# Twelve more warming matmuls in a two-layer conditioned transformer on eight cores

## The chip, the cores and the metric

The kernel runs as one program on eight NeuronCores of one Trainium2 chip. Cores 0 to 3 lie on one die, cores 4 to 7 on the other. The cores exchange nothing: each computes 256 of the 512 tokens of one of four sequences. The metric is the device time of the slowest core in microseconds (us). TensorE (PE) multiplies matrices, VectorE (DVE), ScalarE (ACT) and GpSimd (POOL) do the elementwise work, and SyncE (SP) issues the DMAs. The profile also lists the clock that TensorE was granted: 1.00 is 2.4 GHz, 0.50 is 1.2 GHz.

## The reference

Two transformer layers with 256 channels and 16 heads of 16, each with its norms scaled and shifted by vectors that come from a conditioning vector:

```
# layer 0
g1, g2, s1, s2, sh1, sh2 = split(silu(cond) @ ada_w.T + ada_b, 6)
h = layernorm(x) * (1 + s1) + sh1
x = x + (attention(rope(qkv(h))) @ proj_w.T + proj_b) * g1
h2 = layernorm(x) * (1 + s2) + sh2
x = x + (gelu(h2 @ fc1_w.T + fc1_b) @ fc2_w.T + fc2_b) * g2
# layer 1; the "net" is the two-step tp
tp = swiglu(cond @ w_t1 + b_t1) @ w_t2 + b_t2
shift1, scale1, shift2, scale2 = split(tp, 4)
h = rmsnorm(x, g1) * (1 + scale1) + shift1
x = x + attention(rope(qkv(h))) @ w_ao + b_ao
h = rmsnorm(x, g2) * (1 + scale2) + shift2
x = x + swiglu(h @ w_fc + b_fc) @ w_fo + b_fo
```

## The kernel before

A core holds its sequence with its own 256 tokens (half 0) first and the other 256 (half 1) behind. Layer 0 is computed for both halves, since layer 1's keys need all 512 tokens; layer 1 is computed for half 0 alone. Tokens lie on the partitions (128 at a time) for the norms and channels on the partitions for the matmuls, so each normalized part is turned by TensorE: `turn` transposes `xn` through `eye`, and `modulate` (on ACT or DVE) writes the turned part into `hf` with scale and shift. MLP products run in two parts, a high and a low one (`hh`, `hl`, `wh`, `wl`), which are summed in the same bank. `up` is the MLP's first product (L974), `down` its second (L997), `project` the attention's output product (L947), `qk` the query and key products (L808), `scatter` the spreading of the rotated heads (L838).

All work is cut into pieces, each with an engine. The table `ORDER` gives every piece a place in one list of the whole program, and each engine takes its own pieces of that list in their order. Waits are semaphores, set by what a piece reads and by the PSUM bank that it writes. Six banks (`ring`) are handed out by `places()`: it walks the list and gives each TensorE piece the bank or pair of banks whose last reader stands earliest in the list. So a piece that is added can move the banks of those behind it.

A `warm` piece is a matmul of zeros by zeros (`calm`, 128 x 128 by 128 x 512) into a ring bank, which nobody reads. It waits for the readers of the bank's former contents, and the next piece in TensorE's order stands behind it:

```
def warm(i):
    rooms("warm", i)
    pe.wait_ge(*done("dve", "calm"))
    nc.tensor.matmul(place("warm", i), calm[:, 0:P], calm[:, :], start=True, stop=True
                     ).then_inc(signal["pe", "warm"], 1)
```

There are 41 of them: 24 in the head of the program, the others singly or in small groups. Two stretches matter here.

- Between the layers. TensorE finishes layer 0's last output product, then the net's second step (`net_2`, L741) for layer 1's vectors; ACT lifts its row, TensorE turns that net vector into columns (`column`, L760), and then waits for the second norm of layer 0's other half: DVE's statistics, POOL's root, DVE's `xn`. Two turns (L795) follow with three warm pieces between them, then `up` of layer 0's half 1, and `qk` of layer 1.
- The end of layer 1. Two halves of the output product (`project` 0 and 1, L947), the residual and statistics on DVE for each 128 tokens, roots on POOL, `xn` on ACT for the first 128 tokens and on DVE for the second, two turns (L795), `modulate` on ACT, the high part `hh` on DVE, and then the MLP: 96 matmuls of `up` and 48 of `down` behind each other, and two stores.

Of the kernel before, what the change touches and what calls it, by code (L numbers as in the profile page):

```python
# [107 lines left out]
def query_halves(u):  # L108

    return range(2 - u)  # L110
# [2 lines left out]

NWARM = 41
STEPS = [(u, qh, g) for u in range(LAYERS) for qh in query_halves(u) for g in range(NQ)]


# [47 lines left out]
def head_pieces():  # L167

    pieces = [("dve", "calm")] + [("pe", "warm", i) for i in range(NWARM)] + [("sp", "load", name) for name in LOADS]
    pieces += [("act", "silu"), ("dve", "silu"), ("pool", "select"), ("pool", "pick")]  # L170
# [107 lines left out]
def natural_order():  # L278
    pieces = head_pieces() + first_half_pieces(0) + weight_pieces(range(NPLACE))
    for u in range(LAYERS):  # L280
# [10 lines left out]
ORDER = {  # L291
    ("dve", "calm"): (0,),
# [3 lines left out]
    ("act", "silu"): (12,),  # L296
    ("dve", "silu"): (19,),
    ("pool", "select"): (23,),
# [12 lines left out]
    ("act", "net_gate"): (241,),  # L311
    ("dve", "net_gate"): (377,),
    ("pe", "net_2"): (385,),
    ("dve", "net_2"): (401,),
    ("dve", "stats"): (17, 36, 284, 392, 394, 477, 479, 676, 686),
    ("pool", "root"): (18, 37, 285, 393, 395, 480, 484, 677, 688),
    ("any", "rows"): (20, 45, 304, 397, 403, 486, 492, 679, 689),
    ("pe", "turn"): (33, 48, 305, 398, 406, 491, 494, 683, 691),
    ("any", "modulate"): (34, 60, 306, 404, 407, 493, 496, 684, 693),
    ("any", "bias"): (196, 357, 369, 424, 490, 721),  # L320
    ("pe", "qk"): (39, 42, 63, 68, 415, 416, 499),
    ("any", "take"): (40, 43, 65, 79, 418, 421, 509),
    ("any", "cosine"): (50, 61, 66, 106, 420, 436, 519),
    ("any", "sine"): (52, 55, 72, 115, 422, 437, 510),
    ("any", "rotate"): (53, 62, 75, 121, 423, 438, 521),
    ("any", "high"): (58, 69, 76, 143, 425, 439, 522),
    ("any", "low"): (59, 70, 78, 147, 426, 440, 534),
    ("pe", "scatter"): (64, 74, 87, 176, 431, 442, 535),
    ("any", "place"): (73, 77, 88, 89, 90, 96, 177, 182, 432, 433, 443, 450, 537, 538),
    ("pe", "v"): (113, 137, 482, 582),  # L330
    ("dve", "take_v"): (119, 149, 497, 590),
    ("sp", "load_w"): (49, 56, 110, 138, 142, 151, 207, 218, 266, 363, 410, 444, 505, 506, 525, 573, 613, 623,
        653, 664),
    ("any", "high_w"): (80, 83, 111, 148, 174, 197, 247, 331, 365, 388, 411, 453, 507, 548, 551, 574, 615, 624,
        657, 665),
    ("any", "low_w"): (82, 84, 112, 150, 190, 216, 251, 332, 371, 389, 434, 487, 520, 556, 581, 583, 634, 638,
        661, 692),
    ("any", "gate_w"): (169, 170, 237, 327),
# [4 lines left out]
    ("dve", "reduce"): (101, 102, 103, 114, 120, 129, 134, 135, 155, 156, 159, 165, 168, 173, 179, 184, 195,  # L343
        205, 211, 213, 223, 225, 233, 238, 246, 264, 268, 279, 297, 326, 334, 336, 454, 456, 459, 464, 468,
        470, 472, 474, 483, 489, 498, 501, 527, 528, 531, 532, 543, 549, 553, 557, 565, 567, 571, 577, 588,
        592, 594, 595, 606, 607, 608, 617),
    ("pe", "row"): (116, 580),
    ("dve", "put"): (123, 586),
    ("act", "put"): (118, 584),
# [3 lines left out]
    ("act", "exp"): (130, 152, 157, 162, 172, 187, 192, 200, 217, 219, 221, 231, 234, 253, 257, 259, 269, 275,  # L353
# [5 lines left out]
    ("dve", "lanes"): (191, 214, 248, 271, 302, 317, 370, 380, 630, 648, 662, 668),  # L359
    ("dve", "top"): (145, 175, 185, 220, 270, 280, 347, 558, 578, 598, 618),  # L360
    ("sp", "top_row"): (146, 203, 204, 243, 286, 309, 352, 579, 625, 632),
    ("dve", "inverse"): (228, 272, 321, 381, 649, 669),
    ("any", "output"): (244, 273, 322, 382, 650, 670),
    ("dve", "back"): (255, 278, 323, 383, 656, 671),
    ("pe", "project"): (274, 282, 364, 384, 663, 672),
    ("dve", "residual"): (283, 390, 391, 473, 478, 673, 675, 722, 724),
    ("any", "high_h"): (307, 405, 694),
    ("any", "low_h"): (308, 408, 695),
    ("pe", "up"): (318, 320, 333, 335, 409, 417, 419, 429, 697, 699, 705, 708),
    ("act", "hidden"): (324, 328, 337, 341, 412, 427, 428, 430, 698, 700, 709, 712),  # L370
    ("any", "high_a"): (325, 344, 350, 362, 413, 441, 446, 461, 703, 706, 714, 717),
    ("any", "low_a"): (340, 345, 366, 367, 414, 445, 448, 462, 704, 707, 715, 719),
    ("pe", "down"): (346, 351, 378, 379, 435, 447, 457, 463, 711, 716, 718, 720),
    ("dve", "half"): (466, 476, 515, 536),
    ("sp", "half_row"): (467, 502, 524, 554),
    ("any", "hold"): (533, 559, 569, 612),
    ("pe", "factor"): (596, 597, 626, 654),
    ("act", "factor"): (602, 604, 633, 655),
    ("any", "rescale"): (620, 635, 644, 659),
    ("dve", "merge"): (629, 646, 652, 666),  # L380
    ("dve", "gated"): (701, 702, 710, 713),
    ("sp", "store"): (723, 725),
}


# [1447 lines left out]
```

## Time and profile before

| | |
|---|---|
| time, three runs | 205.8, 206.17, 206.3 us (median 206.17) |
| profiled execution | 206.69 us |
| its span, slowest core (core 2) | 204.8 us |
| spans of the other cores | 199.7 to 204.0 us |
| mean granted clock of the cores | 0.949 to 0.982 |
| TensorE busy, core 2 | 176.6 us, 86% |
| DVE, ACT, POOL busy | 147.8, 104.4, 60.6 us |
| warm pieces (L734) | 41, 16.7 us busy |

The span runs from a core's first to its last instruction; the profiled execution's own time has 1.9 us beside the slowest core's span. Times in the rows below count from the start of the core's span. All eight cores run the same instructions, so that one core can be read against another.

### The profile page before, as it was taken

The numbers are of one execution on the slowest core, as the hardware profiler recorded it, in microseconds if no ns is written. First come the engines' busy times: TensorE is split into PE (matmuls) and PEld (weight loads), VectorE is DVE, ScalarE is ACT, GpSimd is POOL, SyncE is SP. The second block draws the span as 40 slices with busy tenths as digits, with TensorE's granted clock in tenths as the row PEclk, the third lists the DMA queues.
The fourth block names the chain that finished last, engine by engine and source line by source line (L and its number), as shares of the span: only waits on it lengthen the run. The fifth ranks groups of instructions, "written<-read, shape, count | busy, mean of one in ns | idle before, by whom it ended". The sixth has DMA issues, their size and how long they took to land.

```text
span 204.8 us, 4202 instructions; the slowest of 8 cores (199.7 to 204.8 us)
## 1 busy us (share of the span) xinstructions
PE 176.6 (86%) x1547; PEld 122.9 (60%) x1547; DVE 147.8 (72%) x297; ACT 104.4 (51%) x151; POOL 60.6 (30%) x68
## 2 busy tenths in 40 slices
PE   7788889888988999999939998879789889489993
PEld 5466644544434456985728987646545444369993
DVE  3668866898989787927485499894889998641652
ACT  2015840546858757888036486054694496051440
POOL 0410167367525112463152630252240022100500
PEclk9999997999999999999996999996999999957999
DMA  4998053401036100010052000021102303000001
GB/s 87 207 345 275 9 157 88 142 8 48 1 105 210 52 4 0 0 55 2 3 192 115 0 3 0 4 65 40 54 4 53 103 5 102 0 0 3 0 3 51
DMA packets 6628, 13.29 MB, mean 65 GB/s; under 512 B 1488, under 2 KB 2000, under 8 KB 6352
## 3 DMA queue, kind: packets, MB, share of 16 engines
q1 hardware_dynamic: 6608, 13.02, 21.6%
q8 instruction: 13, 0.21, 0.4%
q14 instruction: 7, 0.06, 0.1%
HBM read 12.70 MB, written 0.26 MB: 63 GB/s over the span
## 4 chain that ended last, share of the span: by engine, by line
PE 49%; issue 16%; DVE 15%; ACT 7%; POOL 6%; DMA 4%; SPq 1%; DVEq 0%; ACTq 0%; POOLq 0%
PE ring L974 10%; DVE top L1171 9%; PE ps_o L935 7%; PE ps_b L997 7%; PE ring L856 6%; PE ring L808 4%; PE ring L838 4%; DMA wf<-in_w_f 4%; PE ring L877 4%; ACT pr L1524 3%; DVE half_top L1171 2%; PE ring L820 2%; ACT kt L1502 2%; PE ring L770 2%; POOL wl L1751 1%
## 5 line engine op out<-in xcount | busy, mean ns | idle before, releaser
L1524 ACT ACTIVATE pr<-ring 128x1024 f32<-128x1024 f32 x48 | 47.7, 1024 | 23.6 <-PE ring L877 21.4
L1171 DVE TENSOR_REDUCE top<-ring 128x2 fp32r<-128x1024 f32 (+1 forms) x48 | 48.1, 1041 | 6.8 <-PE ring L856 6.5
L1751 POOL TENSOR_TENSOR wl<-stage,wh 128x512 fp32r<-128x512 f32 x15 | 19.7, 1317 | 51.5 <-DVE wh L1372 42.1
L856 PE MATMUL ring<-kt,qt 64*128 64x512 f32 (+1 forms) x128 | 24.4, 412 | 6.2 <-DVE half_top L1171 2.0
L935 PE MATMUL ps_o<-pr,va 128*17 128x256 f32 x384 | 26.8, 382 | 0.9 <-ACT pr L1524 0.8
L856 PEld LDWEIGHTS ring<-kt,qt 64*128 64x128 f32 x128 | 11.3, 187 | 20.2 <-issue 5.6
L877 PE MATMUL ring<-qt,kt 64*128 64x256 f32 x192 | 21.5, 315 | 1.9 <-ACT pr L1524 0.6
L877 PEld LDWEIGHTS ring<-qt,kt 64*128 64x128 f32 x192 | 14.6, 188 | 11.9 <-issue 4.2
L734 PE MATMUL ring<-calm 128*128 128x512 f32 x41 | 16.7, 512 | 2.0 <-DVE calm L1020 1.5
L808 PE MATMUL ring<-hf,wf 128*128 128x256 f32 x56 | 14.7, 412 | 2.3 <-ACT hf L1461 1.3
L974 PE MATMUL ring<-hh,wh 128*128 128x256 f32 x64 | 14.9, 318 | 1.1 <-DVE hh L1280 1.0
L935 PEld LDWEIGHTS ps_o<-pr,va 128*17 128x17 f32 x384 | 8.4, 96 | 10.2 <-issue 5.1
L1473 ACT ACTIVATE raw<-ring,col 128x256 f32<-128x256 f32 x14 | 5.9, 471 | 16.2 <-PE ring L808 16.2
L974 PE MATMUL ring<-hh,wl 128*128 128x256 f32 x64 | 14.1, 305 | 0.0
L808 PEld LDWEIGHTS ring<-hf,wf 128*128 128x128 f32 x56 | 10.9, 202 | 5.1 <-issue 2.5
L1696 POOL TENSOR_TENSOR rstd<-rstd,minus_half 128x2 f32<-128x2 f32 (+1 forms) x9 | 5.8, 651 | 27.5 <-DVE rstd L1109 17.1
L1171 DVE TENSOR_REDUCE half_top<-ring 128x2 fp32r<-128x512 f32 x16 | 10.5, 686 | 4.0 <-PE ring L856 4.0
L974 PEld LDWEIGHTS ring<-hh,wh 128*128 128x128 f32 x64 | 11.2, 214 | 2.5 <-DVE hh L1280 2.0
L997 PE MATMUL ps_b<-wl,act_h 128*128 128x256 f32 x48 | 12.5, 294 | 0.0
L997 PE MATMUL ps_b<-wh,act_h 128*128 128x256 f32 x48 | 11.9, 281 | 0.0
L734 PEld LDWEIGHTS ring<-calm 128*128 128x128 f32 x41 | 8.9, 229 | 4.8 <-DVE calm L1020 1.5
L974 PEld LDWEIGHTS ring<-hh,wl 128*128 128x128 f32 x64 | 11.2, 215 | 0.0
(141 smaller groups left out, 312.2 us busy)
## 6 DMA issues: line engine op xcount, KB each, us to landing
stage<-in_w_split SPq DMA_DIRECT2D x20, 256.0 KB, 2.8
pr<-in_w_ada SPq DMA_DIRECT2D x3, 512.0 KB, 8.1
wf<-in_w_f SPq DMA_DIRECT2D x4, 256.0 KB, 8.4
wf<-in_w_t SPq DMA_DIRECT2D x1, 1024.0 KB, 6.1
wf<-in_w_f SPq DMA_DIRECT2D x1, 1024.0 KB, 5.4
row<-in_rows SPq DMA_DIRECT2D x1, 640.0 KB, 5.7
qt<-top_t SPq DMA_DIRECT2D x40, 1.0 KB
xs<-in_x SPq DMA_DIRECT2D x2, 256.0 KB, 5.9
```

Of the source, the lines that this page charges most:

```text
L734: nc.tensor.matmul(place("warm", i), calm[:, 0:P], calm[:, :], start=True, stop=True).then_inc(signal["pe", "warm"], 1)
L808: last = nc.tensor.matmul(bank[:, f * TH:(f + 1) * TH], w[:, k, c:c + P], hf[:, k, tokens(h)], start=(k == 0), stop=(k == KC - 1))
L838: last = nc.tensor.matmul(to, sel[rows, part, a, first:first + P], src[rows, slot, f, :], start=(n == 0), stop=(n == 3))
L856: last = nc.tensor.matmul(found[:, e, :], qt[rows, qh, g, a, t * P:(t + 1) * P], kt[rows, g, a, keys_of(u, c)], start=True, stop=True)
L877: last = nc.tensor.matmul(pair[:, e, s * TH:(s + 1) * TH], kt[rows, g, a, t * P:(t + 1) * P], qt[rows, qh, g, a, :], start=True, stop=True)
L935: last = nc.tensor.matmul(ps_o[32 * h:32 * h + HD + 1, n % 2, :], va[:, t, QUAD * g + h, :], pr[:, 2 * pr_pair(n, tp) + h // 2, h % 2, s, ...
L974: last = nc.tensor.matmul(dst, wp[:, k, c:c + P], hp[:, k, tokens(h)], start=(first and k == 0), stop=(hp is hl and k == KC - 1), skip_gro ...
L997: last = nc.tensor.matmul(ps_b[:, t * C:(t + 1) * C], ap[:, slot, s, t * P:(t + 1) * P], wp[:, f, :], start=(f == 0 and t == 0 and wp is w2l),
L1171: nc.vector.tensor_reduce(to.rearrange("p (e c) -> p e c", e=2)[:, :, a * TT + t], found_of(n, m, c), AX_X, ALU.max, negate=True).then_inc ...
L1473: ins = nc.scalar.activation(raw[:, slot, f], place("qk", u, op, h)[:, f * TH:(f + 1) * TH], ACT.Identity, bias=col[:, b:b + 1])
L1524: nc.scalar.activation(pr[:, 2 * pr_pair(n, tp) + a].rearrange("p e s t -> p e (s t)"), pair_of("scores", n, m)[:, :, :], ACT.Exp, scale=SCALE
L1751: nc.gpsimd.tensor_tensor(wl[:, chunk_at(c)], stage[c % NSTAGE][:, :], wh[:, chunk_at(c)].bitcast(F32), ALU.subtract).then_inc(signal["poo ...
```

## The change

`NWARM` goes from 41 to 53, and the `("pe", "warm")` row of `ORDER` gets twelve more places. All numbers behind them in the table are shifted to make room; no other engine's order changes, nor the order of TensorE's other pieces. Where the banks of later pieces move, only `turn` of the three turns and `up` of layer 1 have other banks; of their waits, one on an old softmax row and one on a `modulate` fall away.

```
-NWARM = 41
+NWARM = 53
 ...
     ("pe", "warm"): (1, 2, 3, 4, 6, 7, 11, 13, 14, 15, 16, 21, 24, 27, 35, 38, 46, 51, 57, 67, 81, 85, 94, 128,
-        399, 400, 402, 475, 504, 508, 601, 667, 674, 678, 680, 681, 682, 685, 687, 690, 696),
+        388, 389, 390, 391, 403, 404, 406, 479, 508, 512, 605, 668, 669, 673, 679, 680, 682, 686, 688, 689,
+        690, 691, 692, 693, 696, 698, 701, 702, 708),
```

All lines behind the table stand one lower in the new file (L734 is L735 there, and so on). TensorE's order between the layers, before, from the net's second product to the first products of `up`:

```order
L741 MATMUL ring<-wf,thin 32x256 x8
L760 MATMUL ring<-eye,lifted 128x4 x2
L795 MATMUL ring<-eye,xn 128x128 x4
L734 MATMUL ring<-calm 128x512 x3
L795 MATMUL ring<-eye,xn 128x128 x4
L974 MATMUL ring<-hh,wh 128x256 x2
```

The same place after the change:

```order
L742 MATMUL ring<-wf,thin 32x256 x8
L761 MATMUL ring<-eye,lifted 128x4 x2
L735 MATMUL ring<-calm 128x512 x4
L796 MATMUL ring<-eye,xn 128x128 x4
L735 MATMUL ring<-calm 128x512 x3
L796 MATMUL ring<-eye,xn 128x128 x4
L975 MATMUL ring<-hh,wh 128x256 x2
```

Four pieces now stand between the turned net vector and the first turn. TensorE's order at the end of layer 1, before, from the first half of the output product to the MLP:

```order
L947 MATMUL ring<-wf,hf 128x256 x2
L734 MATMUL ring<-calm 128x512
L947 MATMUL ring<-wf,hf 128x256 x2
L734 MATMUL ring<-calm 128x512 x5
L795 MATMUL ring<-eye,xn 128x128 x2
L734 MATMUL ring<-calm 128x512 x3
L795 MATMUL ring<-eye,xn 128x128 x2
L734 MATMUL ring<-calm 128x512
L974 MATMUL ring<-hh,wh 128x256 x2
```

The same place after the change:

```order
L948 MATMUL ring<-wf,hf 128x256 x2
L735 MATMUL ring<-calm 128x512 x3
L948 MATMUL ring<-wf,hf 128x256 x2
L735 MATMUL ring<-calm 128x512 x10
L796 MATMUL ring<-eye,xn 128x128 x2
L735 MATMUL ring<-calm 128x512 x4
L796 MATMUL ring<-eye,xn 128x128 x2
L735 MATMUL ring<-calm 128x512
L975 MATMUL ring<-hh,wh 128x256 x2
```

Two pieces are added ahead of the second half of the product (three for one), five behind it (ten for five), and one between the two turns (four for three).

## Rows read from the trace of the kernel before

**Rows 1.** Spans and mean granted clock of the cores

```profile
core 1: 199.7 us, clock 0.982
core 2: 204.8 us, clock 0.956
...
core 6: 203.6 us, clock 0.949
```

**Rows 2.** Core 1, stretch: busy us of PE PEld DVE ACT POOL, PEclk, DMA share, GB/s

```profile
174.00:188.00 14.00, 10.96 (x85) 10.02 (x84) 6.85 (x18) 5.62 (x11) 2.42 (x4) 1.00 0.01 1
```

**Rows 3.** Core 2, the same stretch

```profile
174.00:188.00 14.00, 10.19 (x49) 8.63 (x49) 5.52 (x17) 3.95 (x8) 1.09 (x2) 0.76 0.01 1
```

**Rows 4.** Core 2, TensorE in order of time (start, us, instruction, [idle before])

```profile
175.03 1.13 PE L947 MATMUL ring<-wf,hf 128*128 128x256 f32 x4 [0.96 <-DVE hf L1258]
...
175.81 1.50 PE L734 MATMUL ring<-calm 128*128 128x512 f32 x5
...
179.17 0.44 PE L795 MATMUL ring<-eye,xn 128*128 128x128 f32 x2 [1.86 <-ACT xn L1441]
...
182.39 0.80 PE L974 MATMUL ring<-hh,wh 128*128 128x256 f32 x2 [0.99 <-DVE hh L1280]
...
187.25 0.40 PE L974 MATMUL ring<-hh,wh 128*128 128x256 f32 x2
```

**Rows 5.** Core 1, TensorE over the same pieces

```profile
172.34 1.13 PE L947 MATMUL ring<-wf,hf 128*128 128x256 f32 x4 [0.96 <-DVE hf L1258]
...
176.48 0.44 PE L795 MATMUL ring<-eye,xn 128*128 128x128 f32 x2 [1.85 <-ACT xn L1441]
176.68 0.94 PE L734 MATMUL ring<-calm 128*128 128x512 f32 x3
177.46 0.38 PE L795 MATMUL ring<-eye,xn 128*128 128x128 f32 x2
177.59 0.48 PE L734 MATMUL ring<-calm 128*128 128x512 f32 x1
179.25 0.50 PE L974 MATMUL ring<-hh,wh 128*128 128x256 f32 x2 [1.18 <-DVE hh L1280]
...
182.20 0.40 PE L974 MATMUL ring<-hh,wh 128*128 128x256 f32 x2
```

**Rows 6.** Core 1, DVE's second norm part, in order of time

```profile
176.92 0.35 DVE L1129 TENSOR_SCALAR xn<-xs,rstd 128x256 f32<-128x256 f32 x1 [0.66 <-PE ring L795]
```

**Rows 7.** Core 1, ACT's four writes of the turned parts

```profile
176.96 1.73 ACT L1461 ACTIVATE hf<-ring,mod 128x128 f32<-128x128 f32 x4 [0.53 <-PE ring L795]
```

**Rows 8.** Core 2, DVE's residual behind the second output product

```profile
176.20 0.76 DVE L1272 TENSOR_TENSOR xs<-ring,xs 128x256 f32<-128x256 f32 x2 [1.22 <-PE ring L947]
```

**Rows 9.** Core 1 and then core 2, busy time and granted clock between the layers

```profile
100.00:115.00 15.00, 11.69 (x69) 10.22 (x62) 7.14 (x26) 6.64 (x13) 7.03 (x6) 0.77 0.32 105
...
100.00:115.00 15.00, 11.61 (x74) 9.58 (x73) 8.90 (x28) 5.79 (x11) 5.63 (x6) 0.89 0.30 105
```

**Rows 10.** Core 2, all engines between the layers, in order of time

```profile
103.64 0.58 PE L760 MATMUL ring<-eye,lifted 128*128 128x4 f32 x4 [0.59 <-ACT lifted L1530]
...
106.94 0.63 PE L795 MATMUL ring<-eye,xn 128*128 128x128 f32 x4 [2.71 <-DVE xn L1126]
```

**Rows 11.** Core 2, ACT and POOL behind the turns

```profile
110.11 1.28 ACT L1567 ACT_TABLE_LOAD   x1
...
111.95 0.84 ACT L1567 ACTIVATE val<-ring,col 128x256 f32<-128x256 f32 x2 [0.56 <-PE ring L974]
...
114.64 1.80 POOL L1656 TENSOR_TENSOR turned<-raw,trig 128x512 f32<-128x512 f32 x1
```

**Rows 12.** Core 6, busy time and granted clock in the MLP at the end

```profile
193.80:198.40 4.60, 4.60 (x37) 4.60 (x36) 2.02 (x5) 2.10 (x4) 0.00 (x0) 0.81 0.01 4
```

**Rows 13.** Core 6, TensorE's second group of `up`

```profile
185.64 0.40 PE L974 MATMUL ring<-hh,wh 128*128 128x256 f32 x2
```

**Rows 14.** Core 2, busy time and granted clock in a stretch that the change leaves

```profile
130.00:150.00 20.00, 16.10 (x130) 10.27 (x128) 15.02 (x34) 9.49 (x15) 5.34 (x5) 0.91 0.15 42
```

More of the change, by code:

```diff
@@ L313 @@
     ("pe", "net_2"): (385,),
[L314 to L337, printed above, removed]
+    ("dve", "net_2"): (405,),
+    ("dve", "stats"): (17, 36, 284, 396, 398, 481, 483, 684, 697),
@@ new lines @@
+    ("pool", "root"): (18, 37, 285, 397, 399, 484, 488, 685, 699),
+    ("any", "rows"): (20, 45, 304, 401, 407, 490, 496, 687, 700),
+    ("pe", "turn"): (33, 48, 305, 402, 410, 495, 498, 694, 703),
+    ("any", "modulate"): (34, 60, 306, 408, 411, 497, 500, 695, 705),
+    ("any", "bias"): (196, 357, 369, 428, 494, 733),
+    ("pe", "qk"): (39, 42, 63, 68, 419, 420, 503),
+    ("any", "take"): (40, 43, 65, 79, 422, 425, 513),
+    ("any", "cosine"): (50, 61, 66, 106, 424, 440, 523),
+    ("any", "sine"): (52, 55, 72, 115, 426, 441, 514),
@@ new lines @@
+    ("any", "rotate"): (53, 62, 75, 121, 427, 442, 525),
+    ("any", "high"): (58, 69, 76, 143, 429, 443, 526),
+    ("any", "low"): (59, 70, 78, 147, 430, 444, 538),
+    ("pe", "scatter"): (64, 74, 87, 176, 435, 446, 539),
+    ("any", "place"): (73, 77, 88, 89, 90, 96, 177, 182, 436, 437, 447, 454, 541, 542),
+    ("pe", "v"): (113, 137, 486, 586),
+    ("dve", "take_v"): (119, 149, 501, 594),
+    ("sp", "load_w"): (49, 56, 110, 138, 142, 151, 207, 218, 266, 363, 414, 448, 509, 510, 529, 577, 617, 627,
+        657, 670),
@@ L338 @@
+    ("any", "high_w"): (80, 83, 111, 148, 174, 197, 247, 331, 365, 392, 415, 457, 511, 552, 555, 578, 619, 628,
+        661, 671),
+    ("any", "low_w"): (82, 84, 112, 150, 190, 216, 251, 332, 371, 393, 438, 491, 524, 560, 585, 587, 638, 642,
+        665, 704),
     ("any", "gate_w"): (169, 170, 237, 327),
     ("pe", "peaks"): (95, 97, 98, 108, 109, 122, 131, 133, 139, 153, 158, 163, 166, 171, 178, 183, 193, 198,
[3 rows of a table removed]
[3 rows of a table added]
     ("dve", "reduce"): (101, 102, 103, 114, 120, 129, 134, 135, 155, 156, 159, 165, 168, 173, 179, 184, 195,
-        205, 211, 213, 223, 225, 233, 238, 246, 264, 268, 279, 297, 326, 334, 336, 454, 456, 459, 464, 468,
@@ L345 @@
[L345 to L349, printed above, removed]
+        205, 211, 213, 223, 225, 233, 238, 246, 264, 268, 279, 297, 326, 334, 336, 458, 460, 463, 468, 472,
+        474, 476, 478, 487, 493, 502, 505, 531, 532, 535, 536, 547, 553, 557, 561, 569, 571, 575, 581, 592,
+        596, 598, 599, 610, 611, 612, 621),
@@ L350 @@
+    ("pe", "row"): (116, 584),
+    ("dve", "put"): (123, 590),
+    ("act", "put"): (118, 588),
     ("pe", "scores"): (127, 141, 154, 161, 167, 186, 189, 199, 210, 212, 215, 229, 232, 240, 245, 249, 250,
[2 rows of a table removed]
[2 rows of a table added]
     ("act", "exp"): (130, 152, 157, 162, 172, 187, 192, 200, 217, 219, 221, 231, 234, 253, 257, 259, 269, 275,
[2 rows of a table removed]
[2 rows of a table added]
     ("pe", "values"): (160, 164, 181, 188, 194, 202, 208, 209, 226, 227, 236, 242, 254, 258, 260, 261, 288,
[2 rows of a table removed]
-    ("dve", "lanes"): (191, 214, 248, 271, 302, 317, 370, 380, 630, 648, 662, 668),
@@ L360 @@
[L360 to L382, printed above, removed]
[2 rows of a table added]
+    ("dve", "lanes"): (191, 214, 248, 271, 302, 317, 370, 380, 634, 652, 666, 674),
+    ("dve", "top"): (145, 175, 185, 220, 270, 280, 347, 562, 582, 602, 622),
+    ("sp", "top_row"): (146, 203, 204, 243, 286, 309, 352, 583, 629, 636),
@@ new lines @@
+    ("dve", "inverse"): (228, 272, 321, 381, 653, 675),
+    ("any", "output"): (244, 273, 322, 382, 654, 676),
+    ("dve", "back"): (255, 278, 323, 383, 660, 677),
+    ("pe", "project"): (274, 282, 364, 384, 667, 678),
+    ("dve", "residual"): (283, 394, 395, 477, 482, 681, 683, 734, 736),
+    ("any", "high_h"): (307, 409, 706),
+    ("any", "low_h"): (308, 412, 707),
+    ("pe", "up"): (318, 320, 333, 335, 413, 421, 423, 433, 709, 711, 717, 720),
+    ("act", "hidden"): (324, 328, 337, 341, 416, 431, 432, 434, 710, 712, 721, 724),
@@ new lines @@
+    ("any", "high_a"): (325, 344, 350, 362, 417, 445, 450, 465, 715, 718, 726, 729),
+    ("any", "low_a"): (340, 345, 366, 367, 418, 449, 452, 466, 716, 719, 727, 731),
+    ("pe", "down"): (346, 351, 378, 379, 439, 451, 461, 467, 723, 728, 730, 732),
+    ("dve", "half"): (470, 480, 519, 540),
+    ("sp", "half_row"): (471, 506, 528, 558),
+    ("any", "hold"): (537, 563, 573, 616),
+    ("pe", "factor"): (600, 601, 630, 658),
+    ("act", "factor"): (606, 608, 637, 659),
+    ("any", "rescale"): (624, 639, 648, 663),
@@ L383 @@
+    ("dve", "merge"): (633, 650, 656, 672),
+    ("dve", "gated"): (713, 714, 722, 725),
+    ("sp", "store"): (735, 737),
 }
```

20 rows, old and new, of the table ORDER are left out of this document.

## The prediction

> **What bounds the kernel now.** I read the spans of the cores first. The slowest, core 2, needs 204.8 us, core 1 only 199.7, with the same instructions, and their mean clocks differ: 0.956 against 0.982 [rows 1]. So I laid core 1 and core 2 beside each other, first by busy time and clock in stretches, then in order of time. From 174 to 188 core 1 has 1.00 all along [rows 2], core 2 a mean of 0.76 [rows 3]: 14.0 x 0.24 x 2 = 6.7 us at 1.2 GHz instead of 2.4. The six other cores read 0.76 too. This is the end of layer 1, where every engine waits for the one before it: second output product, residual, statistics, turns, then the MLP, which TensorE runs without a pause.
>
> From the start of the second output product to the second group of `up`, core 2 takes 187.25 - 175.03 = 12.22 us [rows 4], core 1 takes 182.20 - 172.34 = 9.86 [rows 5]. From there to the end both take the same: 204.8 - 187.25 = 17.55 and 199.7 - 182.20 = 17.50. So the lower clock costs core 2 **2.36 us**, nearly all of it on the path: 0.45 before `up` starts (7.36 against 6.91), 1.91 in its first group of 24 (4.86 against 2.95). Ahead of the fall stand five warm pieces, then 1.86 us without work until `xn` comes [rows 4]. Core 1 has the same pieces and a wait of 1.85 [rows 5] and kept its clock. The same waits fell on seven cores and not on one: the place lies near the edge, and a little more work in it should tip it.
>
> **The end of layer 1: eight pieces.** One warm piece behind another takes (0.94 - 0.48) / 2 = 0.23 us at full clock [rows 5].
>
> Two go ahead of the second output product, where TensorE idles 0.96 us for DVE's last transposition [rows 4]: 0.46 us, hidden.
>
> Five go behind it. Five take 1.50 us [rows 4], five more 1.15: the ten run from 175.81 to 178.5, and the turn starts at 179.17, so the wait of 1.86 shrinks to 0.7 and nothing comes late. The ninth writes the bank that the residual reads; DVE is done with that at 176.20 + 0.76 = 176.96 [rows 8], when the fifth or sixth runs. What hides the ten is the chain residual, statistics, root, `xn`; at 1.2 GHz they would need twice the time, and that cover is too short (rival c).
>
> The eighth goes between the turns and is not free. In core 1 DVE's `xn` is ready at 176.92 + 0.35 = 177.27 [rows 6], but the second turn starts at 177.46, right behind the third piece [rows 5]. A fourth puts it 0.23 later. ACT writes the first two parts until 176.96 + 1.73 / 2 = 177.83 [rows 7], and the second turn ends at 177.46 + 0.38 = 177.84, so there is no slack, and `hh` and `up` move with it. Bounds 0 and 0.23; I take **0.2 lost**, near the upper end since the row shows no slack.
>
> What goes if the clock stays is 2.36 us; what is late next is the same MLP, 17.5 us of it as in core 1.
>
> **Between the layers: four pieces.** Core 2 has a mean of 0.89 from 100 to 115: 15 x 0.11 x 2 = 3.3 us at 1.2 GHz, core 1 one of 0.77 [rows 9], and no core kept its clock here. The four start when the net vector's columns are done, 103.64 + 0.58 = 104.22. Three take 0.94 [rows 5], four 1.17, so they end at 105.4, at half clock at 106.6; the turn starts at 106.94 [rows 10]. They delay nothing, and the wait of 2.71 shrinks to 1.5.
>
> What a kept clock gives here is capped by ACT. Its table load ends at 110.11 + 1.28 = 111.39, and the activation then waits 0.56 us for `up` [rows 11]. With `up` earlier the load decides: activation, high part, low part and POOL's cosine (`turned` from 114.64) move by 0.56 at most, and the scatter behind them. Bounds 0 and 0.56. The nearest row to a remaining wait of 1.5 is the 1.86 of the last stage, where seven fell and one did not, so I take **0** as the likelier value and keep 0.56 for the range.
>
> **Sum.** 206.69 of the profiled execution (204.8 of span and 1.9 around it) - 2.36 + 0.2 = 204.5. The median of the runs stands 0.5 below that execution, so 206.17 - 2.36 + 0.2 = **204.0 us**. The slowest core should still be one that also fell where no piece is added, as core 2 did between 130 and 150 [rows 14].
>
> **Rivals.**
>
> (a) The clock holds between the layers as well: 204.0 - 0.56 = 203.4. For it: the idle stretch is broken by about 1 us of matmuls. Against it: all eight cores lost the clock there. If everything behind is then 0.56 earlier, the fall between 130 and 150 may miss the slowest core too; its 20 x 0.09 x 2 = 3.6 us at half clock are worth at most 1.8, so down to 201.7, and about 202 with a part of that.
>
> (b) Nothing comes of it, because the clock is lost in the last stage all the same or the gain is given back inside the MLP. Lost all the same: 206.17 + 0.2 = 206.4. Against it: core 1 kept its clock with fewer pieces. Given back: core 6 ran at 0.81 from 193.8 to 198.4 [rows 12], and from its second group to the end took 203.6 - 185.64 = 17.96 [rows 13], 0.4 more than core 2. If such stretches of 4.6 us covered the whole MLP once all cores run it at full clock, 17.5 / 4.6 x 0.4 = 1.5 would go: 205.5 on the slowest core.
> The Trainium skill speaks for that second branch: "TensorE: Matmul & The Clock Gate", section "Seeing it yourself", says that a die falls to 13/16 of its clock once three of its cores run dense matmuls, and stays there while the load lasts; by that rule the time would be this 205.5. The trace agrees with the size, 0.81, but only two cores of one die show it at the end, and for 4.6 us of 17.5.
>
> (c) Slower: the queue of ten. If TensorE is already at 1.2 GHz when they begin, the ten take about 2 x 2.3 = 4.6 us from 175.8, to 180.4, 1.2 past the turn's start, and the four another 1.84 between the turns, 1.1 more than the 177.46 - 176.68 = 0.78 that the three take at full clock [rows 5]. It decides if the clock falls before 175.8 and stays down until `up`: 206.17 + 1.2 + 1.1 = 208.5 if `up` is as slow as before. Against it: core 2 issued its five at 2.4 GHz (1.50 us, and 0.23 each fits no other clock), so the fall came after them.
>
> That the change doesn't add what it says is excluded by the order: only the pieces were put in, and no other engine's order moved.
>
> **How the numbers follow.** Last stage kept, nothing between the layers: 0.48, 204.0. Both kept: 0.30, 203.4; with the later fall gone as well: 0.07, about 202. Nothing comes of it: 0.11, 205.5 to 206.4. Slower: 0.04, 208.5. 0.3% is 0.6 us here, about what a measurement of this kernel can tell from no change; so faster means below 205.55. The first three cases and a small part of (b) make 0.86 faster; the rest of (b) 0.10 the same; 0.04 slower. The range reaches from 202.0, the low end of (a), to 205.4: 204.0, three stretches like core 6's (1.2), and 0.13 to 0.2 for runs like the highest of before (206.3).
>
> **What would show it.** The clock from the second output product to the second group of `up` at 1.00 in most cores and in the slowest one, that stretch near 9.86 + 0.2 = 10.1 us, the second turn about 1.2 us behind the first instead of 0.98, and 17.5 us behind it. Between the layers, the four pieces end before 105.3 in core 2's time, and the turn is no later against the net's product. It would be wrong if the slowest core still reads near 0.76 in the last stage, if the MLP shows 0.81 for most of its length, or if the first turn there starts behind the ten pieces instead of behind `xn`.

## The result and the profile after

| | before | after |
|---|---|---|
| time, median (runs) | 206.13 us (205.8 to 206.3) | 203.03 us (202.89 to 203.88) |
| profiled execution | 206.69 us | 203.01 us |
| its slowest core | core 2, 204.8 us, clock 0.956 | core 5, 201.2 us, clock 0.981 |
| other cores | 199.7 to 204.0 us | 198.8 to 200.1 us |

The changed kernel is faster by 3.1 us: ratio 0.986, 95% interval 0.982 to 0.990. The forecast was 204.0.

Spans and granted clocks after; they answer to [rows 1]:

```profile
core 5: 201.2 us, clock 0.981
core 6: 198.8 us, clock 0.999
```

**The end of layer 1.** Busy time of PE, PEld, DVE, ACT, POOL and granted clock in the stretch of [rows 2, 3], and then TensorE in order of time in core 5, as in [rows 4, 5]:

```profile
174.00:188.00 14.00, 12.15 (x83) 10.74 (x82) 5.83 (x17) 5.45 (x11) 1.10 (x2) 1.00 0.00 1
```

```profile
173.66 1.13 PE L948 MATMUL ring<-wf,hf 128*128 128x256 f32 x4 [0.49 <-DVE hf L1259]
174.44 2.67 PE L735 MATMUL ring<-calm 128*128 128x512 f32 x10
177.81 0.44 PE L796 MATMUL ring<-eye,xn 128*128 128x128 f32 x2 [0.69 <-ACT xn L1442]
178.00 1.17 PE L735 MATMUL ring<-calm 128*128 128x512 f32 x4
179.01 0.38 PE L796 MATMUL ring<-eye,xn 128*128 128x128 f32 x2
...
180.81 0.51 PE L975 MATMUL ring<-hh,wh 128*128 128x256 f32 x2 [1.16 <-DVE hh L1281]
...
183.75 0.40 PE L975 MATMUL ring<-hh,wh 128*128 128x256 f32 x2
```

All eight cores read 1.00 here; before, one did. From the second output product to the second group of `up` core 5 takes 183.75 - 173.66 = 10.09 us, where core 2 took 12.22 [rows 4]. The first turn still starts when ACT's `xn` comes, with 0.69 us of waiting left of 1.86. The second turn stands 1.20 behind the first, where core 1 had 0.98 [rows 5].

**Between the layers.** TensorE in core 5, in order of time, against [rows 10]:

```profile
101.95 1.07 PE L742 MATMUL ring<-wf,thin 128*32 128x256 f32 x16
103.62 0.58 PE L761 MATMUL ring<-eye,lifted 128*128 128x4 f32 x4 [0.59 <-ACT lifted L1531]
104.06 1.18 PE L735 MATMUL ring<-calm 128*128 128x512 f32 x4
106.85 0.66 PE L796 MATMUL ring<-eye,xn 128*128 128x128 f32 x4 [1.62 <-DVE xn L1127]
...
135.90 0.76 PE L796 MATMUL ring<-eye,xn 128*128 128x128 f32 x4
...
171.35 1.13 PE L948 MATMUL ring<-wf,hf 128*128 128x256 f32 x4
```

The wait ahead of the turn has gone from 2.71 to 1.62. ACT and POOL behind the turns, against [rows 11]:

```profile
109.72 1.28 ACT L1568 ACT_TABLE_LOAD   x1
111.20 0.84 ACT L1568 ACTIVATE val<-ring,col 128x256 f32<-128x256 f32 x2 [0.19 <-PE ring L975]
```

```profile
113.89 1.81 POOL L1657 TENSOR_TENSOR turned<-raw,trig 128x512 f32<-128x512 f32 x1
```

The activation comes 0.75 us earlier than in core 2, and POOL's cosine too. Granted clock from 100 to 115, core 5 and then core 2 after; and core 5 from 130 to 150, against [rows 14]:

```profile
100.00:115.00 15.00, 12.22 (x82) 9.66 (x82) 8.89 (x28) 6.14 (x12) 6.42 (x6) 1.00 0.31 105
130.00:150.00 20.00, 16.40 (x140) 10.05 (x138) 15.40 (x35) 10.73 (x16) 5.33 (x5) 0.91 0.15 43
```

```profile
100.00:115.00 15.00, 12.79 (x69) 11.06 (x62) 6.93 (x27) 6.63 (x13) 7.22 (x6) 0.77 0.30 105
```

Four cores kept the clock between the layers (3, 5, 6, 7), four lost it. The slowest core is one that kept it here. It lost it once in the attention behind, as core 2 did before, and, again as core 2, once between 20 and 40, in a stretch that the change leaves; none of the other seven did that. Core 2 before and then core 5 after:

```profile
20.00:40.00 20.00, 17.78 (x159) 10.19 (x155) 14.83 (x25) 8.92 (x12) 8.69 (x12) 0.91 0.37 104
20.00:40.00 20.00, 17.77 (x163) 10.17 (x155) 14.94 (x26) 8.90 (x12) 8.69 (x12) 0.91 0.39 118
```

Core 5 starts the net's product at 101.95, the other seven start it between 99.31 and 100.31.

**Where the time went.** The net's product starts at nearly the same time in both slowest cores, so they can be laid side by side from there. Core 2 before:

```profile
101.98 1.07 PE L741 MATMUL ring<-wf,thin 128*32 128x256 f32 x16
...
136.66 0.76 PE L795 MATMUL ring<-eye,xn 128*128 128x128 f32 x4
...
172.71 1.13 PE L947 MATMUL ring<-wf,hf 128*128 128x256 f32 x4
```

| stretch | core 2 before | core 5 after | difference |
|---|---|---|---|
| net's product to layer 1's turn of half 1 | 34.68 | 33.95 | -0.73 |
| that turn to the first output product | 36.05 | 35.45 | -0.60 |
| first output product to the end | 32.07 | 29.88 | -2.19 |

Together 3.5 us, and 0.1 more of the time beside the span: the 3.7 us between the two executions.

On the chips of the experiments pairs of cores or whole dies often ran at about 0.81 for most of the span, in the kernel before as in all others, so where whole kernels are compared it is by the spans of cores whose pair held a mean clock above 0.94 ("undisturbed cores"), and by whole runs only where all eight cores did. For the kernel before that mean span is 202.33 us (58 spans), 202.45 (28) and 202.29 (100) in the three groups of runs, for the changed kernel on the first chip 199.44 (32). The undisturbed cores of a profiled execution are called readable.

### The profile page after: what moved, and what is told of

It is laid out like the page before. It is cut to its first block, busy times and chain, and to the rows that moved or that the text cites. A ratio compares the mean times of both kernels' runs of the same rounds, so it can differ in the third digit from the quotient of the medians.

```text
span 201.2 us, 4226 instructions; the slowest of 8 cores (198.8 to 201.2 us)
## 1 busy us (share of the span) xinstructions
PE 174.9 (87%) x1559; PEld 121.4 (60%) x1559; DVE 148.0 (74%) x297; ACT 104.5 (52%) x151; POOL 60.8 (30%) x68
## 4 chain that ended last, share of the span: by engine, by line
PE 51%; DVE 16%; issue 15%; ACT 7%; POOL 6%; DMA 2%; DVEq 0%; ACTq 0%; POOLq 0%
PE ring L975 9%; PE ps_o L936 8%; DVE top L1172 8%; PE ps_b L998 7%; PE ring L857 6%; PE ring L839 4%; PE ring L878 4%; ACT pr L1525 4%; PE ring L809 4%; DVE half_top L1172 2%; DMA xs<-in_x 2%; PE ring L821 2%; PE ring L771 2%; POOL rstd L1697 1%; POOL wl L1752 1%
## 5 line engine op out<-in xcount | busy, mean ns | idle before, releaser
L735 PE MATMUL ring<-calm 128*128 128x512 f32 x53 | 19.2, 477 | 2.1 <-DVE calm L1021 1.5
L809 PE MATMUL ring<-hf,wf 128*128 128x256 f32 x56 | 13.1, 383 | 2.0 <-ACT hf L1462 1.3
L975 PE MATMUL ring<-hh,wh 128*128 128x256 f32 x64 | 13.4, 291 | 1.6 <-DVE hh L1281 1.6
L735 PEld LDWEIGHTS ring<-calm 128*128 128x128 f32 x53 | 10.9, 218 | 5.2 <-DVE calm L1021 1.5
L809 PEld LDWEIGHTS ring<-hf,wf 128*128 128x128 f32 x56 | 10.3, 190 | 4.3 <-issue 1.9
L975 PE MATMUL ring<-hh,wl 128*128 128x256 f32 x64 | 12.7, 280 | 0.0
L975 PEld LDWEIGHTS ring<-hh,wh 128*128 128x128 f32 x64 | 9.9, 188 | 2.7 <-DVE hh L1281 2.1
L975 PEld LDWEIGHTS ring<-hh,wl 128*128 128x128 f32 x64 | 9.8, 188 | 0.0
```

What stands on the lines that cost most here:

```text
L809: last = nc.tensor.matmul(bank[:, f * TH:(f + 1) * TH], w[:, k, c:c + P], hf[:, k, tokens(h)], start=(k == 0), stop=(k == KC - 1))
L975: last = nc.tensor.matmul(dst, wp[:, k, c:c + P], hp[:, k, tokens(h)], start=(first and k == 0), stop=(hp is hl and k == KC - 1), skip_gro ...
```

## The experiments

The theory: the gain is the clock that the eight pieces keep at the end, paid with 0.2 us, and the four between the layers add little. The rivals: the four carry the gain; it comes from the banks that moved; or any TensorE instruction, however short, would do. In kernels 1, 2, 4, 6 and 7 L735 of the changed kernel is L733 (the table has fewer lines), in 5 it is L736.

**1. The eight at the end alone.**

```
-NWARM = 53
+NWARM = 49
-        388, 389, 390, 391, 403, 404, 406, 479, 508, 512, 605, 668, 669, 673, 679, 680, 682, 686, 688, 689,
+        403, 404, 406, 479, 508, 512, 605, 668, 669, 673, 679, 680, 682, 686, 688, 689,
```

> Only the eight added pieces at the end of layer 1; none between the layers. Clock theory (work in TensorE's waits keeps it at 2.4 GHz, and each place acts for itself): the stretch from the second output product to the second group of up takes about 10.1 us in nearly all cores instead of 12.2, all cores still lose the clock between the layers, 206.1 - 2.2 = 203.9 us. Rival (the gain is mostly a shift of later falls that the four pieces between the layers start): near 205.5.

Spans 198.5 to 204.9 us, time 206.71 in the one run with all cores undisturbed, beside 206.12 and 206.09 of the kernel before; mean of undisturbed cores 201.20 (32). Core 4, the slowest, from 100 to 115, 130 to 155 and 174 to 188:

```profile
100.00:115.00 15.00, 11.69 (x75) 10.05 (x74) 7.85 (x28) 4.95 (x9) 4.75 (x5) 0.77 0.30 105
130.00:155.00 25.00, 21.37 (x170) 13.46 (x171) 18.82 (x41) 12.02 (x19) 8.06 (x8) 0.86 0.12 34
174.00:188.00 14.00, 11.54 (x75) 9.01 (x76) 7.65 (x23) 4.58 (x9) 2.48 (x3) 1.00 0.00 1
```

All eight cores read 1.00 at the end and take 10.09 us there, and all eight lost the clock between the layers. Core 4 lost it between the layers for longer, twice more in the attention, and once in its first 40 us (its net product starts at 103.12): the gain at the end is there, and the slowest core is late for other reasons. The same kernel on the same chip again:

> The eight at the end alone once more (the first time most runs ran at 0.81 for long stretches). Theory that each place acts for itself: last stage at 10.1 us and 1.00 in all cores, the clock lost between the layers in all, 203.9 us. Rival (the places are coupled, since an earlier fall or gain shifts where the later ones lie): last stage kept as well, but more falls between 130 and 150, 204.5 to 206.

Mean 201.12 (22). All four readable cores kept the end (10.09 and 10.10) and lost the first place.

**2. The four between the layers alone.**

```
-NWARM = 53
+NWARM = 45
-        388, 389, 390, 391, 403, 404, 406, 479, 508, 512, 605, 668, 669, 673, 679, 680, 682, 686, 688, 689,
-        690, 691, 692, 693, 696, 698, 701, 702, 708),
+        388, 389, 390, 391, 403, 404, 406, 479, 508, 512, 605, 673, 679, 688, 691, 692, 693, 696, 698, 701, 708),
```

> Only the four added pieces between the layers; the end of layer 1 as before. Clock theory: about half of the cores keep 2.4 GHz between the layers and reach the next scatter 0.7 us earlier, the last stage stays at 12.2 us in most cores; the slowest core is then one of those that gained 0.7 or one that did not: 205.4 to 206.1 us, with the later fall in the attention moved by luck up to 0.6 lower. Rival (shift of later falls): 204 or less.

Mean of undisturbed cores 200.29 (30), 2.0 below before: more than the eight at the end bring. Core 2 and then core 7, between the layers and at the end:

```profile
100.00:115.00 15.00, 12.22 (x83) 9.70 (x82) 8.58 (x29) 6.64 (x13) 7.12 (x6) 1.00 0.29 105
174.00:188.00 14.00, 11.12 (x88) 10.62 (x89) 6.85 (x17) 6.30 (x13) 3.20 (x4) 1.00 0.00 1
...
100.00:115.00 15.00, 12.79 (x79) 10.51 (x79) 8.44 (x28) 5.79 (x11) 4.84 (x6) 0.89 0.36 105
174.00:188.00 14.00, 10.76 (x53) 9.25 (x54) 5.26 (x16) 4.25 (x8) 1.10 (x2) 0.76 0.00 1
```

Core 2 kept both places, with no piece added at the end and the same wait of 1.86 us there as core 7, which lost both:

```profile
175.70 0.44 PE L794 MATMUL ring<-eye,xn 128*128 128x128 f32 x2 [1.86 <-ACT xn L1440]
...
178.54 0.44 PE L794 MATMUL ring<-eye,xn 128*128 128x128 f32 x2 [1.86 <-ACT xn L1440]
```

The same kernel again:

> The four between the layers alone once more. Each place for itself: the last stage keeps its 12.2 us in nearly all cores, also in those that kept the clock between the layers, 205.4 us. Coupled places: the cores that keep it between the layers keep it at the end too and lie near 199, and the slowest is one that lost both, 203.5 to 205.5.

Mean 199.90 (32). Over both, eight of twelve readable cores kept the clock between the layers, and all eight kept it at the end too; of the four that lost the first, one kept the end.

**3. The twelve pieces with 32 columns in place of 512.** The weight loads stay as they are, and so do places and banks.

```
+NARROW = (24, 25, 26, 27, 36, 37, 43, 44, 45, 46, 47, 51)
...
-                    nc.tensor.matmul(place("warm", i), calm[:, 0:P], calm[:, :], start=True, stop=True
+                    n = 32 if i in NARROW else 2 * TH
+                    nc.tensor.matmul(place("warm", i)[:, 0:n], calm[:, 0:P], calm[:, 0:n], start=True, stop=True
```

> All twelve added pieces at their places, with the same banks and waits as in the changed kernel, but each with 32 columns instead of 512. Clock theory: the work is what counts, so the clock falls between the layers and in the last stage as before, and the time is that of before, 206.1 us (or 0.2 less, since nothing delays the second turn). Rival (the moved banks and the two waits that fell away are what helps): 203.0 us as with the full pieces.

Mean of undisturbed cores 201.09 (40); 204.57 in the one undisturbed run. Core 3, TensorE in order of time:

```profile
101.75 0.60 PE L735 MATMUL ring<-calm 128*128 128x32 f32 x4
104.52 0.66 PE L796 MATMUL ring<-eye,xn 128*128 128x128 f32 x4 [2.17 <-DVE xn L1127]
...
172.69 1.13 PE L948 MATMUL ring<-wf,hf 128*128 128x256 f32 x4 [0.82 <-DVE hf L1259]
173.47 1.96 PE L735 MATMUL ring<-calm 128*128 128x512 f32 x10
176.83 0.44 PE L796 MATMUL ring<-eye,xn 128*128 128x128 f32 x2 [1.40 <-ACT xn L1442]
...
182.61 0.40 PE L975 MATMUL ring<-hh,wh 128*128 128x256 f32 x2
```

The stage takes 9.92 us at full clock in both readable cores; both lost the first place. So did cores 6 and 7, whose clock held until there (1.00 from 40 to 100, 0.86 from 100 to 112). Again:

> All twelve added pieces with 32 columns instead of 512. If the moving columns are what keeps the clock: 206. If what surrounds them (each still loads 128 x 128 zeros as weights, and the banks have moved) does most of it: 204 or less, with the last stage at 1.00 in most cores.

Mean 200.99 (22), 206.04 in its undisturbed run; no core of the profiled execution was undisturbed. The narrow pieces bring 1.2 to 1.5 us of mean span, the full ones 2.9. They are no substitute for the full ones, nor are they without effect; whether their weight loads or their mere presence does it was not separated.

**4. Three pieces between the last turns, not four.**

```
-NWARM = 53
+NWARM = 52
-        690, 691, 692, 693, 696, 698, 701, 702, 708),
+        690, 691, 692, 693, 696, 698, 701, 708),
```

> The changed kernel with three pieces between the two turns at the end as before, not four (eleven added). Clock theory with the fourth piece on the path: clock kept in the last stage, second turn 0.98 us behind the first instead of 1.2, last stage 9.9 us instead of 10.1, 203.0 - 0.2 = 202.8 us. Rival (the fourth is needed for the clock): several cores fall to 1.2 GHz behind the turns, 204.5 to 205.

Mean 199.99 (28). No core of the profiled execution was undisturbed. The same kernel again, beside the changed one:

> Three pieces between the two last turns, not four. If the fourth delays the second turn and the three keep the clock: last stage 9.9 us instead of 10.1 in all cores, spans 0.2 us below those of the changed kernel. If the fourth is needed for the clock: some cores with 1.2 GHz behind the turns, a last stage of about 12, and spans above the changed kernel's.

Core 1:

```profile
171.17 1.13 PE L946 MATMUL ring<-wf,hf 128*128 128x256 f32 x4 [0.49 <-DVE hf L1257]
...
175.30 0.44 PE L794 MATMUL ring<-eye,xn 128*128 128x128 f32 x2 [0.72 <-ACT xn L1440]
175.50 0.94 PE L733 MATMUL ring<-calm 128*128 128x512 f32 x3
176.28 0.38 PE L794 MATMUL ring<-eye,xn 128*128 128x128 f32 x2
...
181.04 0.40 PE L973 MATMUL ring<-hh,wh 128*128 128x256 f32 x2
```

The second turn is back at 0.98 behind the first, and the stage takes 181.04 - 171.17 = 9.87 us, at full clock in all four readable cores. The fourth piece costs 10.09 - 9.88 = 0.21 us and isn't needed for the clock there. In the mean span, 199.63 (44) against 199.42 (40) of the changed kernel beside it, the 0.21 is not visible.

**5. The banks alone.** The twelve added places keep their banks, and their pieces issue nothing.

```
+EMPTY = (24, 25, 26, 27, 36, 37, 43, 44, 45, 46, 47, 51)
...
+                    if i in EMPTY:
+                        return
```

> The changed kernel's banks and waits, but the twelve added pieces issue nothing on TensorE. Theory that the work in the waits counts: 206.1 us as before, the clock lost between the layers in all cores and at the end in nearly all. Rival (moved banks and the two waits that fell away): 203 to 204.

Mean 202.78 (28) beside 202.45 (28) of before; undisturbed runs 207.5 and 206.01, before 206.08. Seven of eight cores lost the clock between the layers, five at the end. Core 7:

```profile
174.00:188.00 14.00, 10.21 (x45) 8.14 (x43) 6.42 (x19) 3.41 (x6) 1.56 (x3) 0.76 0.00 1
```

So the moved banks alone bring no gain that shows; the pieces do.

**The changed kernel again, on the chip of 4 (second time), 6 and 7.**

> The changed kernel itself, on the chip of the experiments, as their measure. Spans of cores whose die holds its clock: mean near 199.4 us as in its first profile; last stage 10.1 us in all of them; clock between the layers lost in about half.

203.16 and 203.95 us in its undisturbed runs, mean span 199.42 (40): the first result holds on another chip. All eight cores kept the end (10.08 to 10.09), five the first place.

**6. More pieces where the clock still falls.** Nine between the layers, one of them ahead of the turned net vector; two in the head of the program; three around the turns of layer 1's norm of half 1; three in place of four between the last turns.

```
-NWARM = 53
+NWARM = 62
-    ("pe", "warm"): (1, 2, 3, 4, 6, 7, 11, 13, 14, 15, 16, 21, 24, 27, 35, 38, 46, 51, 57, 67, 81, 85, 94, 128,
-        388, 389, 390, 391, 403, 404, 406, 479, 508, 512, 605, 668, 669, 673, 679, 680, 682, 686, 688, 689,
-        690, 691, 692, 693, 696, 698, 701, 702, 708),
+    ("pe", "warm"): (1, 2, 3, 4, 6, 7, 11, 13, 14, 15, 16, 21, 24, 27, 35, 38, 46, 51, 57, 67, 81, 85, 94, 94.5, 96.5, 128,
+        386.5, 388, 389, 390, 391, 391.1, 391.2, 391.3, 391.4, 403, 404, 406, 479, 486.1, 486.2, 498.5, 508, 512, 605,
+        668, 669, 673, 679, 680, 682, 686, 688, 689, 690, 691, 692, 693, 696, 698, 701, 708),
```

> Three pieces between the last turns, and ten more elsewhere: eight between the net vector and the first turn instead of four, one between the net's product and its columns, three between 130 and 140 around layer 1's second keys, two near 27. If each wait that is filled keeps the clock there: lost in nearly no core between the layers, in few between 130 and 150, spans about 0.6 to 1 us below the changed kernel's, 202.0 us. If the moved banks and the pieces get in the way of attention's products: no faster than the changed kernel.

Undisturbed runs 201.45, 201.52, 201.63 and 203.0 us; ratio to the kernel before 0.977, interval 0.969 to 0.985; mean span 199.14 (48). TensorE of core 2, the fastest, between the layers:

```profile
101.04 0.58 PE L759 MATMUL ring<-eye,lifted 128*128 128x4 f32 x4 [0.16 <-ACT lifted L1529]
101.48 2.08 PE L733 MATMUL ring<-calm 128*128 128x512 f32 x8
104.28 0.66 PE L794 MATMUL ring<-eye,xn 128*128 128x128 f32 x4 [0.71 <-DVE xn L1125]
```

The nine hide in the same wait, of which 0.71 us is left, and all eight cores kept the clock there and at the end. Only one core lost it anywhere ahead of the last stores, core 0 near 145. None of its four undisturbed runs took as long as the shorter of the changed kernel's two on that chip, 203.16, so this version is probably the faster one; between these two kernels there are too few runs for an interval. Which of its pieces help was not separated: no core of it lost the clock in the first 40 us, where two of them went, and 23 of the 70 readable cores of all other kernels did.

**7. Twelve more behind the second output product.** Twenty-two stand there, more than the wait holds.

```
-        690, 691, 692, 693, 696, 698, 701, 702, 708),
+        690, 691, 691.01, 691.02, 691.03, 691.04, 691.05, 691.06, 691.07, 691.08, 691.09, 691.1, 691.11, 691.12,
+        692, 693, 696, 698, 701, 702, 708),
```

> Twelve more pieces between the second output product and the first turn, 22 instead of ten, with the same banks for all other pieces. If the wait of 0.7 us left there is the cover and pieces cost 0.23 each beyond it: first turn 12 x 0.23 - 0.7 = 2.1 us later, last stage 12.2 us instead of 10.1 with the clock still at 1.00, 205.1 us. If they cost nothing (turn held by something else as well): 203.0.

Undisturbed runs 204.06 to 205.34 us, mean span 201.52 (86), 2.1 over the changed kernel. Core 4:

```profile
174.15 1.13 PE L946 MATMUL ring<-wf,hf 128*128 128x256 f32 x4 [0.49 <-DVE hf L1257]
174.93 5.39 PE L733 MATMUL ring<-calm 128*128 128x512 f32 x22
180.16 0.38 PE L794 MATMUL ring<-eye,xn 128*128 128x128 f32 x2
...
186.05 0.39 PE L973 MATMUL ring<-hh,wh 128*128 128x256 f32 x2
```

The turn no longer waits for `xn`, it starts right behind the pieces, and the stage takes 186.05 - 174.15 = 11.90 us, 1.81 over the changed kernel, at full clock in all eight cores. So ten pieces lie inside the wait and cost nothing, and what goes beyond it is paid in full.

All readable cores of the profiled executions together ("added" counts pieces over the kernel before):

| kernel | added between, at the end | kept between | kept at the end | the stage, kept |
|---|---|---|---|---|
| before | 0, 0 | 0 of 8 | 1 of 8 | 9.86 |
| 5, banks | none issued | 1 of 8 | 3 of 8 | 9.86 |
| 3, first time | 4, 8 of 32 columns | 0 of 2 | 2 of 2 | 9.92 |
| 1, twice | 0, 8 | 0 of 12 | 12 of 12 | 10.09 |
| 2, twice | 4, 0 | 8 of 12 | 9 of 12 | 9.86 |
| changed, two chips | 4, 8 | 9 of 16 | 16 of 16 | 10.09 |
| 4, second time | 4, 7 | 3 of 4 | 4 of 4 | 9.88 |
| 7 | 4, 20 | 5 of 8 | 8 of 8 | 11.90 |
| 6 | 9, 7 | 8 of 8 | 8 of 8 | 9.88 |

## Why the prediction was right, and where it was wrong

**The end of layer 1: right, and by its own terms.** Predicted were 2.36 gained and 0.2 paid, so -2.16; the last stretch is 2.19 shorter. The stage was to take 10.1 us and took 10.09, the second turn to stand 1.2 behind the first and stood 1.20, the wait ahead of the turn to be 0.7 and was 0.69, and 201.2 - 183.75 = 17.5 us follow, as before. Kernel 1 shows that the eight pieces keep the clock by themselves (12 of 12), kernel 5 that nothing else of the edit does, kernel 4 that the fourth piece costs 0.21. In core 5 ACT shows why, since it now waits for the second turn, which it didn't in [rows 7]:

```profile
179.43 0.81 ACT L1462 ACTIVATE hf<-ring,mod 128x128 f32<-128x128 f32 x2 [0.34 <-PE ring L796]
```

**The cover of the ten: right, and a little larger than the row says.** By 0.69 us of idle time twelve further pieces of 0.23 would have cost 2.76 - 0.69 = 2.07; kernel 7 paid 1.81. The missing 0.26 is most likely in how a row is read: one piece alone is shown with 0.48 us, but another behind it adds only 0.23 [rows 5], so a group's shown end lies 0.25 behind the time at which the next instruction could start. In kernel 7 the turn does start at 180.16, ahead of the shown end of the 22 pieces, 174.93 + 5.39 = 180.32. Nor did the ninth piece's bank delay the ten: they stand (2.67 - 0.48) / 9 = 0.24 apart, as DVE's residual frees it in time [rows 8].

**Between the layers: wrong.** The step that failed is "so I take 0 as the likelier value and keep 0.56 for the range". Half the cores kept the clock, the slowest among them, and it gained 0.73 by layer 1's turn of half 1. That the slowest was one of them is chance: on the second chip it is core 5 of the profiled execution, 201.4 us, which lost this place. Two things were wrong. The place was judged by its nearest row, a wait of 1.86 us lost in seven of eight; with 1.62 us left it was kept in 25 of 40 cores (kernels with four pieces there), so that row was no measure of this place. And the cap was no cap: I treated ACT's table load as fixed, but it stands on ACT behind the `modulate` of the second turn, and with TensorE at full clock that came earlier too (from 109.07 to 108.68). The load moved from 110.11 to 109.72, and the activation behind it waits 0.19 for `up` where it waited 0.56 [rows 11].

**The attention behind: mis-sized.** That the slowest core would be one that falls without a piece, as core 2 did [rows 14], was right: 0.91 from 130 to 150 in both. But the fall came later in core 5 (0.50 from 145.7 to 149.1, in core 2 0.51 from 138.9 to 142.3), and the stretch to the first output product is 0.60 shorter: a core without a fall there takes 34.60 (core 2 of kernel 2), so the fall cost 1.45 before and 0.85 after. Only rival (a) had a price for such a gain, up to 1.8. From the net's product to the first output product a core without any fall takes 68.55 us (core 2 of kernel 2), core 2 before took 70.73 and core 5 after 69.40: of 2.2 us the change won back 1.33, and kernel 6, with 68.6 to 68.7 in seven of eight cores, nearly all.

What made these two the slowest lies earlier, where the prediction did not look. After the change cores 0, 3 and 7 fell in the attention too and need 199.3 to 200.1 us; only core 5 fell in its first 40 us as well. Over all traces the 23 readable cores that fell there start the net's product at 101.9 us in the mean, the 55 others at 100.0.

**That the two places can be summed: wrong.** By the prediction the four pieces were worth 0 and the eight 2.16. In mean span the eight alone bring 1.1 to 1.3 us, the four alone 2.0 to 2.6, both 2.9. The traces show where, in means over the readable cores:

| kernel (readable cores) | net's product to first output product | last stage |
|---|---|---|
| before (8) | 70.30 | 11.93 |
| 1, the eight (12) | 70.80 | 10.09 |
| 2, the four (12) | 69.01 | 10.45 |
| changed (16) | 69.28 | 10.09 |

The eight save 1.84 in the last stage. The four alone save 1.48 of the same time, beside 1.29 ahead of it, so with both the last stage is won only once. The 0.50 that kernel 1 loses ahead of it is no cost that is shown: single cores of it and of before lie anywhere from 69.3 to 71.9. Without added pieces at the end, all nine cores that kept the clock between the layers kept it at the end (kernels 2 and 5), and 15 of the 19 that lost it lost it again (these and before); in kernel 2 by itself 8 of 8 kept it and 3 of 4 lost it. So a fall at one place goes with a fall at a later one, with the same work and the same 1.86 us wait there. Why was not shown: the runs tell that both go together, not whether the shift of time or the fall itself decides it.

**The sum.** From 206.17, -2.16 was taken; the median moved by -3.10. The slowest core gave -0.73 and -0.60 beyond the forecast, 0.1 came beside the span, and 0.5 of it is no gain: the execution profiled before stood that much above its median, the one after does not (203.01 and 203.03). The slowest core thus did what rival (a) describes, and 203.0 lies below its 203.4 by a part of the later fall. So the forecast's own terms account for 2.16 of the 3.10, and the rest came from places that it had put at nothing.

**Rivals (b) and (c).** The clock was not lost all the same, and not given back: no core of the profiled execution after shows 0.81 anywhere, and from 183 to 201 core 5 reads:

```profile
183.00:201.00 18.00, 15.10 (x128) 14.90 (x126) 8.45 (x14) 5.14 (x11) 2.73 (x2) 0.98 0.05 15
```

The 0.02 missing is a fall in the last microsecond. On the other two chips 0.81 did hold for most of a span; in kernel 3, core 4:

```profile
40.00:100.00 60.00, 56.69 (x515) 34.18 (x508) 44.52 (x68) 39.66 (x49) 21.84 (x18) 0.81 0.13 42
```

It came in the kernel before too (cores at 211 to 219 us with mean clocks of 0.80 to 0.86 over the span), so it is no answer to the change.
The Trainium skill, "TensorE: Matmul & The Clock Gate", section "Seeing it yourself", has a die at 13/16 while three of its cores run dense matmuls; the 0.81 agrees in size, but all eight cores ran the last MLP at 1.00 up to about its last microsecond in the profiled executions of the changed kernel on the first chip and of kernel 6, so the rule as stated did not set the time here.
Rival (c) needed a queue of ten at 1.2 GHz; in all 16 cores the ten ran at full clock.

## What to carry to other kernels

A wait on the path of an engine whose clock falls can be filled with matmuls that nobody reads, as long as they end before the wait does: here ten in 2.67 us cost nothing, 0.21 was paid for one placed where no slack was, and 1.81 for twelve too many. Price a kept clock by laying a core that kept it beside one that lost it, and follow every instruction behind it on each engine before calling one a cap. Count over many cores, not one: which places lose the clock differs from core to core, an earlier fall goes with a later one, and the slowest of eight sets the time. Read the slowest core's clock over its whole span, not only where pieces are to be added.

## What was not expected of the hardware

- Places are not independent: with nothing added at the end, 9 of 9 cores that kept the clock between the layers kept it at the end, and 4 of 19 of the others.
- Pieces of 32 columns, with 10 taking 1.96 us beside 2.67 (some of them the old wide ones), still brought 1.2 to 1.5 us of the 2.9, and the two readable cores kept the end; all four cores at full clock until there lost it between the layers.
- On two chips cores stood at about 0.81 for most of the span in every kernel, often two cores of a die and not the other two; on the first chip the profiled execution after shows none.
- One fall in the first 40 us goes with a net's product 1.9 us later, and the slowest core of both first profiles, core 2 before and core 5 after, is one that had it.
